# Handing over sums by groups of four units, and announcing gathered rows by ring blocks, in the convolutions of a graph network

## The edit

A bank now takes the sums of four units side by side, with one count for the group in each direction where there was one per unit: the matmuls wait once in four units for rows, one-hots and a free bank, and VectorE waits once in four for the sums. SyncE's thresholds for releasing ring blocks are divided by four. Rows are counted by one semaphore for each ring block instead of two, and announced and awaited by blocks. The adds stay one per unit, each behind the one before it.

```diff
-def make_frees(nc, dve, link, free_f, free_row, s_ends, s_free):
+def make_frees(nc, dve, link, free_f, free_row, s_ends, s_free, shift=0):
...
+    if shift:
+        link(nc.vector.tensor_copy(free_row[:, :], free_f[:, :]))
+        link(nc.vector.tensor_scalar(free_row[:, :], free_row[:, :], shift, None, ALU.arith_shift_right))
+        link(nc.vector.tensor_copy(free_f[:, :], free_row[:, :]))
...
-    AHEAD = 4
+    JOINT = 4
+    SHARED = UL // JOINT
...
+        need_row = sb(ctx, f"{name}_needs", [1, UNITS // JOINT], I32)
...
-        rows_in = [sem(f"{name}_rows_in{v}") for v in range(SLOTS)]
+        rows_in = [sem(f"{name}_rows_in{v}") for v in range(NB)]
...
                 def announce(b, r):
 
-                    for k in range(PB * b, PB * b + PB):
-                        sp.wait_ge(rows_in[k], 32 * (r + 1))
-                        sp.sem_inc(rows_ready, 1)
+                    sp.wait_ge(rows_in[b], 16 * PC * (r + 1))
+                    sp.sem_inc(rows_ready, 1)
...
-                                                bass.IndirectOffsetOnAxis(idx[:, c:c + 1], 0)).then_inc(rows_in[c // 2 % SLOTS], 16)
+                                                bass.IndirectOffsetOnAxis(idx[:, c:c + 1], 0)).then_inc(rows_in[b % NB], 16)
...
-                        if c % 2:
-                            last.then_inc(onehot_done, 1)
+                    if b % JOINT == JOINT - 2:
+                        last.then_inc(onehot_done, 1)
...
                         n = m * UL + b
-                        dve.wait_ge(sum_done, n + 1 + 2 * UL)
-                        dve.wait_ge(add_done, n + R)
+                        if b % JOINT == 0:
+                            dve.wait_ge(sum_done, n // JOINT + 1 + USED)
+                        if n:
+                            dve.wait_ge(add_done, n)
                         t = flat[:, bass.ds(tiles[b] * width, width)]
-                        nc.vector.tensor_tensor(t, t, sums[:, b % R, 0:width], ALU.add).then_inc(add_done, 1)
+                        nc.vector.tensor_tensor(t, t, sums[:, n // JOINT % R, b % JOINT * width:(b % JOINT + 1) * width], ALU.add).then_inc(add_done, 1)
...
-                make_frees(nc, dve, Link(dve, s_dve), free_f, free_row, s_ends, s_free)
-                dve.sem_inc(add_done, R)
+                make_frees(nc, dve, Link(dve, s_dve), free_f, free_row, s_ends, s_free, shift=2)
...
-                    _, regs = nc.values_load_multi_w_load_instructions(
-                        table_row[0:1, 1:3, bass.ds(m * UL, UL)], engines=[mybir.EngineType.PE], min_val=0, max_val=READY + 1 + UNITS,
+                    _, slots = nc.values_load_multi_w_load_instructions(
+                        table_row[0:1, 1, bass.ds(m * UL, UL)], engines=[mybir.EngineType.PE], min_val=0, max_val=NB * PB - 1,
                         skip_runtime_bounds_check_because=why)
-                    slots = [nc.s_assert_within(r, 0, NB * PB - 1, skip_runtime_bounds_check_because=why) for r in regs[0:UL]]
-                    needs = regs[UL:2 * UL]
+                    _, needs = nc.values_load_multi_w_load_instructions(
+                        need_row[0:1, bass.ds(m * SHARED, SHARED)], engines=[mybir.EngineType.PE], min_val=0, max_val=READY + 1 + UNITS // PB,
+                        skip_runtime_bounds_check_because=why)
                     for b in range(UL):
                         n = m * UL + b
-                        pe.wait_ge(rows_ready, needs[b] & COUNTS)
-                        pe.wait_ge(onehot_done, n + 1)
-                        pe.wait_ge(add_done, n + 1 + R - AHEAD)
+                        if b % JOINT == 0:
+                            pe.wait_ge(rows_ready, needs[b // JOINT] & COUNTS)
+                            pe.wait_ge(onehot_done, n // JOINT + 1)
+                            if n >= R * JOINT:
+                                pe.wait_ge(add_done, n - R * JOINT + JOINT)
                         for j in range(2):
-                            last = nc.tensor.matmul(sums[:, b % R, 0:width], S[:, u * CH + 2 * b + j, :],
+                            last = nc.tensor.matmul(sums[:, n // JOINT % R, b % JOINT * width:(b % JOINT + 1) * width], S[:, u * CH + 2 * b + j, :],
                                                     flat[:, bass.ds(slots[b] * (2 * width) + j * width, width)], start=j == 0, stop=j == 1)
-                        last.then_inc(sum_done, 1)
+                        if b % JOINT == JOINT - 1:
+                            last.then_inc(sum_done, 1)
```

More of the change, by code:

```diff
@@ L1670, in conv_phase @@
         sum_done, add_done = sem(f"{name}_sum_done"), sem(f"{name}_add_done")
+        s_needs = sem(f"{name}_needs_ready")
         s_idx, s_lists, s_dlu, s_ends, s_free, s_dve = (sem(f"{name}_{x}") for x in ("idx_in", "lists", "dlu_in", "ends_in", "free_ready", "dve"))
@@ L1696, in _ @@
                 sp.dma_start(table_row[0:1, 0:2, :], AP(unit_table.tensor, 0, [[0, 1], [UNITS, 2], [1, UNITS]])).then_inc(s_lists, 16)
-                sp.dma_start(table_row[0:1, 2, :], AP(unit_table.tensor, 3 * UNITS, [[0, 1], [1, UNITS]])).then_inc(s_lists, 16)
+                sp.dma_start(table_row[0:1, 2, :], AP(unit_table.tensor, 2 * UNITS, [[0, 1], [1, UNITS]])).then_inc(s_lists, 16)
                 sp.dma_start(dlu_col[:, :], dlu_cols).then_inc(s_dlu, 16)
@@ L1714, in _ @@
                     announce(b % NB, b // NB)
-                sp.sem_inc(rows_ready, UL * UITERS - TILES + 1 - PAIRS)
+                sp.sem_inc(rows_ready, 1 + (UL * UITERS - TILES) // PB - (PAIRS - 1) // PB)
             @block.gpsimd
@@ L1773, in iteration @@
                         fc.finish(dve, m, u, i)
-                make_frees(nc, dve, Link(dve, s_dve), free_f, free_row, s_ends, s_free)
-                dve.sem_inc(add_done, R)
+                make_frees(nc, dve, Link(dve, s_dve), free_f, free_row, s_ends, s_free, shift=2)
                 dve.wait_ge(s_lists, 32)
+                last_of = table_row[0:1, 2, :].rearrange("o (g j) -> o g j", j=JOINT)[:, :, JOINT - 1:JOINT].rearrange("o g j -> o (g j)")
+                nc.vector.tensor_copy(need_row[:, :], last_of).then_inc(s_needs, 1)
                 dve.wait_ge(s_dlu, 16)
@@ L1812, in _ @@
                 pe.wait_ge(s_lists, 32)
+                pe.wait_ge(s_needs, 1)
                 if fc:
```

## The program it belongs to

```python
def gcn_conv(x, src, dst, W, b, n):
    h = x @ W
    ...                                   # self loops are added to src and dst: s, d
    norm = dinv[s] * dinv[d]
    msg = h[s] * norm[:, None]
    out = jax.ops.segment_sum(msg, d, num_segments=n)
    return out + b

x = relu(batch_norm(gcn_conv(x, src, dst, W1, b1, n), g1, be1))   # 256 -> 128 features
x = relu(batch_norm(gcn_conv(x, src, dst, W2, b2, n), g2, be2))   # 128 -> 64 features
out = relu(concatenate([x0, x1, x2]) @ Wfc + bfc)
```

## Where the time went without the edit

| what | before |
|---|---|
| timed runs, median | 6798.64 us |
| profiled execution, span | 8414.3 us |
| gathers of the convolutions, first and last start | 3729.4 and 8311.0 us |
| 4400 to 4800 us (first convolution): busy PE / DVE / POOL | 140.70 / 109.36 / 264.38 us of 400 |
| the same stretch: granted TensorE clock, DMA share | 0.60, 0.18 |
| 7200 to 7600 us (second convolution): busy PE / DVE / POOL | 194.30 / 109.31 / 262.08 us of 400 |
| the same stretch: granted TensorE clock, DMA share | 0.55, 0.14 |

### Profiler output for the unedited kernel

One profiled execution on the slowest core, in us unless ns is written; L12 is line 12 of the kernel. 1 busy time (PEld: TensorE's weight loads), 2 busy tenths in 40 slices (PEclk: granted clock), 3 DMA queues, 4 the chain that ended last, 5 costly groups with the idle time before them and its releaser, 6 DMA issues. The chain is left out here.

```text
span 8414.3 us, 113509 instructions
## 1 busy us (share of the span) xinstructions
PE 4784.4 (57%) x27409; PEld 3579.8 (43%) x27409; DVE 3592.5 (43%) x10995; ACT 2129.4 (25%) x6088; POOL 4741.7 (56%) x4797
## 2 busy tenths in 40 slices
PE   3687777777877877753333333333544555444545
PEld 2455455555555554543233233323434444444434
DVE  6566555666666565662222222222322222222224
ACT  4455555555555555540000000000100000000001
POOL 3644444444444444356666666666366666666665
PEclk9888888888888888875666565556555555555555
DMA  6655445555555554451111111111211111111114
GB/s 201 202 148 151 144 141 148 146 148 153 147 150 148 153 145 144 116 177 45 46 46 46 46 47 47 46 46 47 51 29 30 30 30 30 30 29 30 30 25 135
DMA packets 518284, 778.47 MB, mean 93 GB/s; under 512 B 144324, under 2 KB 394972, under 8 KB 517481
## 3 DMA queue, kind: packets, MB, share of 16 engines
q0 software_dynamic: 176288, 376.45, 17.6%
q1 hardware_dynamic: 303586, 359.85, 13.7%
q10 hardware_dynamic: 37783, 34.96, 1.3%
HBM read 693.70 MB, written 81.14 MB: 92 GB/s over the span
## 5 line engine op out<-in xcount | busy, mean ns | idle before, releaser
L1724 POOL DMA_INDIRECT c_g<-conv_table,c_idx x3128 | 2963.7, 947 | 1651.4 <-issue 922.3
L1803 PE MATMUL c_sums<-c_g,acc 128*128 x7040 | 1606.3, 395 | 2576.2 <-issue 1272.4
L1803 PEld LDWEIGHTS c_sums<-c_g,acc 128*128 128x128 f32 x7040 | 1482.8, 298 | 2798.8 <-issue 2744.7
L1036 POOL DMA_INDIRECT acc<-gat_table,ga_idx x1564 | 1517.6, 970 | 1716.3 <-DVE ga_wg L1288 1184.2
L1767 DVE TENSOR_TENSOR acc<-acc,c_sums 128x128 f32 (+1 forms) x1760 | 443.5, 252 | 3288.4 <-DMA ga_h<-h_parts 1158.5
L1365 PE MATMUL ga_dstp<-ga_oht,ga_h 128*128 128x256 bf16 x5280 | 902.8, 305 | 337.6 <-issue 327.6
L1415 PE MATMUL ga_sums<-ga_wg,ga_S 128*128 128x265 f32 x3520 | 1038.1, 438 | 98.4 <-issue 58.0
L1221 DVE SCALAR_TENSOR_TENSOR ga_prod<-acc,ga_a_dst,ga_dstp 128x512 f32<-128x512 f32 x880 | 628.2, 739 | 652.9 <-issue 431.5
L1365 PEld LDWEIGHTS ga_dstp<-ga_oht,ga_h 128*128 128x128 bf16 x5280 | 558.5, 107 | 671.6 <-issue 492.2
L1415 PEld LDWEIGHTS ga_sums<-ga_wg,ga_S 128*128 128x128 f32 x3520 | 705.4, 212 | 323.9 <-issue 118.5
L1752 DVE TENSOR_SCALAR acc<-iota_row,c_dcol 128x128 f32<-128x128 f32 x3520 | 810.8, 305 | 1.3 <-issue 0.3
(11 more groups left out here) (247 smaller groups left out, 3639.5 us busy)
## 6 DMA issues: line engine op xcount, KB each, us to landing
ga_h<-h_parts SPq DMA_DIRECT2D x880, 192.0 KB
ga_dl<-dl_rows SPq DMA_DIRECT2D x110, 512.0 KB
c_g<-conv_table,c_idx POOLq DMA_INDIRECT x3128
acc<-gat_table,ga_idx POOLq DMA_INDIRECT x1564
h_parts<-h_split SPq DMA_DIRECT2D x14, 1344.0 KB
gat_table<-h_out SPq DMA_DIRECT2D x14, 952.0 KB
x_rows<-md_x SPq DMA_DIRECT2D x14, 896.0 KB
fc_x<-x_rows ACTq DMA_DIRECT2D x98, 128.0 KB
```

Of the source, the lines that this page charges most:

```text
L1036: pool.indirect_dma_start(G[:, (v * PC + j) * HROW:(v * PC + j + 1) * HROW], None, gat_table, bass.IndirectOffsetOnAxis(idx[:, c:c + 1], 0 ...
L1724: pool.indirect_dma_start(G[:, c % (2 * SLOTS), :], None, table, bass.IndirectOffsetOnAxis(idx[:, c:c + 1], 0)).then_inc(rows_in[c // 2 % ...
L1803: last = nc.tensor.matmul(sums[:, b % R, 0:width], S[:, u * CH + 2 * b + j, :], flat[:, bass.ds(slots[b] * (2 * width) + j * width, width) ...
```

## Forecast, written ahead of the run

The prediction took GpSimd's gathers to bound the convolutions, about 2964 + 922 = 3886 us unchanged. Of ring waits scaled to 480 us it took off about 100 us, from 6798.64 to 6700 us, range 6540 to 6850 us.

## Timing with the edit

New time over old: 1.0025, so close to no change.

The kernel after takes 6811.43 us (median of nine runs, 6801.84 to 6824.41), the kernel before 6797.61 us in the same runs (6786.97 to 6802.91). The ratio is 1.0025, with an interval of 1.0016 to 1.0034: slower by 13.8 us between the medians and by 17 by the ratio (11 to 23 over its interval), where 100 us less were forecast. Now and then an execution is far longer than the rest, as the one of 8414.3 us that the prediction was read from, and two of the twelve with the rows alone (9143.83 and 17221.18 us; that kernel's median is 6801.35 us with them and 6800.63 without), and the ratios leave such executions out. The profile after is therefore set beside a second trace of before, with a span of 6798.8 us.

What follows compares the result with a forecast made beforehand.

Steps and rivals of the forecast that it cites:

- late adds: In the convolutions, VectorE's adds 6 us apart hold up TensorE's matmuls, so SyncE releases ring blocks late and GpSimd waits.
- a deeper buffer between TensorE and VectorE: Four units per bank let 16 units instead of four lie between the engines, about eight given the one-hots; about 100 us won.
- the gathers set the pace, and TensorE and VectorE have time to spare: In the convolutions, gathers take 947 ns with 0.30 us between; TensorE is busy about 0.9 us per 2.5 us unit, VectorE less.
- What can be won is the other part: GpSimd waits 593.5 us: GpSimd's 214 waits for ring blocks SyncE has not released, 593.5 us; a fifth to a quarter of 480 us won.
- scaling the profile's times by 0.81: Profiled execution 8414.3 us, timed one 6798.64, so the ring waits of 593.5 us count as 480 us at most.
- the change leaves the gathers alone: In the convolutions, GpSimd's 3128 gathers and the time between them stay at about 2964 + 922 = 3886 us.
- the strongest way to slower: Rows held longer in the ring add 0.5 us to each of 214 waits, nothing won: 6885 us; slower by over 0.2%: 0.22.

## Afterwards

### Why the prediction was wrong

It forecast 6700 us, since late adds were thought to hold up the ring of gathered rows, and a deeper buffer between TensorE and VectorE was to win back about 100 us of GpSimd's waits. The measured time is 6811.43 us against 6797.61, a ratio of 1.0025 (1.0016 to 1.0034).

**The main cause.** Both kernels run at the pace of GpSimd's 3128 gathers, so nothing could be won on the other engines, and the change made the gathers 9.1 us slower (busy 2969.5 us, 2960.4 before) and the ends of the two convolutions 5.5 us longer: together 14.6 us, beside 13.8 between the medians. The gathers got slower because VectorE's one-hots now run while gathers start: with the one-hots left out of both kernels the gathers take 2957.8 us after the change and 2957.4 before.

**Right: the gathers set the pace, and TensorE and VectorE have time to spare.** In the kernel after, GpSimd waits for nothing but its own issue from the first gather of a convolution to its last, and TensorE waits 2137.2 us for announced rows. A detail was off without moving the forecast: a unit comes every 2.2 us and not every 2.5, as 1760 units share the rows of 1564 pairs (3913 us of gathers and issue over 1760).

**Wrong: "What can be won is the other part: GpSimd waits 593.5 us".** This is the step that failed. Those waits for ring blocks belonged to the one long execution of 8414.3 us that was traced. A second trace of the same kernel, of 6798.8 us, has 0.3 us of them. The late adds of VectorE, 6 us apart and more, were of that execution too. A group of matmuls did begin right behind such an add, half a microsecond from its start (0.25 us from its end, and not half a microsecond, as was read), but the add itself had waited for a sum. As far as that trace's semaphore records go, the add at 5019.43 us and SyncE's release at 5019.32 both follow a count of sums (`sum_done`) at 5019.30, 5.1 us behind the modelled end of the last passes (5014.19); in the second trace such a count follows 0.01 us behind. Why the sums were late there stays open.

**Wrong: scaling the profile's times by 0.81.** The factor, timed median over profiled span, took every part of the long execution to be stretched alike. A gather took 947 ns in it and 946 in the second trace, so the pace had not been stretched at all. Of the 1615.5 us between the two traces 1026.1 lie ahead of the first gather (it starts at 3729.4 and at 2703.3 us), and 579.2 between there and the last gather's start (4581.6 and 4002.4 us), where GpSimd's 593.5 us of ring waits lie. Those waits did not shrink by a fifth in the usual execution; they were not in it.

**Wrong: the change leaves the gathers alone.** They were counted as a fixed price. The price depends on what VectorE does in the first 0.3 us of each: 945 ns on average after the change where one-hots don't run through them, 956 (first convolution) and 973 ns (second) where they do, and the change raised the number of these from 73 to 636 in some 2,870 gathers. The term that carries the pace, put at no change, grew by 9.1 us.

**Not counted at all: the end of a convolution.** Handing over four units at once means that sixteen matmul passes must end before the first add; before, eight passes and two adds followed the last rows. From the start of the last gather to the next stage it is 9.8 us where it was 7.0. With the last group alone handed over unit by unit the ends are 7.8 us and the ratio 1.0018 (1.0008 to 1.0027); as long an end comes with the rows announced by blocks alone (7.87 and 7.75 us).

**The forecast of the strongest way to slower missed too.** It had rows kept longer in the ring, at 0.5 us more for each of the 214 ring waits. The groups do keep them longer, but no gather waited for a block after the change, so the ring of ten blocks has slack enough for it.

**Which half did it.** With the rows announced by blocks alone the kernel took 6801.35 us against 6800.48 (ratio 1.0008, 0.9999 to 1.0018); with the groups alone 6818.78 us (1.0030, 1.0018 to 1.0041).

### What to carry to other kernels

Before a wait is priced, set the profiled span beside the timed median. Where they differ by a quarter, take a second trace and see which waits are left in it: here 593.5 us became 0.3. Where one engine is busy from end to end, fewer handshakes on the others had nothing to win here and cost in two places: at the end of the stage, where a larger group finishes later, and by moving the other engines' work against the busy one's. Whether a coarser hand-over pays where the receiver's waits are the limit was not tested; the last group of one is better handed over finely, as the ends of 7.8 us in place of 9.8 show.

### What the runs showed of the hardware

The small collision between VectorE and a gather was not expected. A gather slows down where one-hots run all through its first 0.3 us, by some 10 ns on average in the first convolution and 28 in the second, and by 0.13 us in the longest case shown (1.07 us); a one-hot further on in it, or an add that reads PSUM, leaves it at 945 to 946 ns. So it is the place of VectorE's work, not its amount, that counts: the same one-hots cost 3.0 us of gathers before (2960.4 - 2957.4) and 11.7 us after (2969.5 - 2957.8). The Trainium skill, page "SBUF — State Buffer", section "Who interferes with whom", says that `tensor_scalar`, where its operands meet the conditions, can enter a mode in which VectorE also uses the pair of ports that it shares with GpSimd, and that whichever engine issues second is then blocked for the whole instruction. The one-hot is a TENSOR_SCALAR between SBUF tiles, and the trace agrees in which operation collides. In size it doesn't: a one-hot takes 0.22 us (four in 0.87), and the gathers that it meets grow by some 10 and 28 ns on average. That a port is the reason no run here shows.

TensorE's granted clock rose with the groups and won nothing. Stretches of the two convolutions and of the attention stage ahead of them, in the second trace of before (us; busy and count of PE, PEld, DVE, ACT and POOL; granted clock, DMA share, GB/s):

```profile
400.00:2400.00 2000.00, 1902.24 (x15992) 1381.33 (x16191) 1752.15 (x3997) 1544.43 (x4600) 1442.82 (x1420) 0.99 0.72 217
2800.00:4600.00 1800.00, 948.19 (x3240) 742.34 (x3240) 574.52 (x2530) 0.00 (x0) 1361.51 (x1440) 0.50 0.19 53
4900.00:6600.00 1700.00, 1088.21 (x3775) 842.02 (x3774) 548.54 (x2571) 95.53 (x175) 1286.06 (x1359) 0.51 0.14 34
```

and after the change:

```profile
2800.00:4600.00 1800.00, 715.53 (x3232) 663.89 (x3232) 566.98 (x2525) 0.00 (x0) 1362.29 (x1438) 0.61 0.18 53
4900.00:6600.00 1700.00, 906.46 (x3776) 829.73 (x3776) 524.76 (x2567) 96.12 (x176) 1287.52 (x1355) 0.57 0.14 33
```

With a unit's four passes about every 2.2 us the clock was at its lower level, 1.2 GHz (0.50 and 0.51 of full speed on average); with sixteen in a row it was at 2.4 GHz for part of the time, 0.61 and 0.57 on average. In the stretch of the first convolution the passes took 715.53 us in place of 948.19, and TensorE waited longer for rows (2137.2 us in all, 1551.8 before).
